# A one-hot ramp read from PSUM, and the third edge chunk's numbers and places loaded in the attention

**Profiler page.** The page is one execution under the profiler, slowest core; times in us unless marked ns, Lnnn a source line. Parts: engine busy times, 40 slices in busy tenths (PEclk is TensorE's granted clock), DMA queues, the critical chain, the costliest instruction groups (busy, mean ns, idle before and its releaser), DMA issues. The chain is left out here.

```text
span 3472.6 us, 56883 instructions
## 1 busy us (share of the span) xinstructions
PE 1976.0 (57%) x17472; PEld 1461.5 (42%) x17472; DVE 1922.6 (55%) x4516; ACT 932.5 (27%) x2108; POOL 1614.4 (46%) x1655
## 2 busy tenths in 40 slices
PE   6655556555655555534255667645555555654487
PEld 5544444344444444423223556534444444554222
DVE  7475555555555555533232222236565666987899
ACT  1133333333333333323112111000010110117544
POOL 1316555555655566644664545556565665000000
PEclk9776565555555566556565798766666766885699
DMA  7931111111111111127221112223333333334000
GB/s 249 318 100 29 27 28 29 27 28 27 29 28 27 29 28 28 29 76 246 51 56 33 43 37 43 55 64 103 94 92 94 101 101 86 118 113 160 0 0 10
DMA packets 423538, 246.23 MB, mean 71 GB/s; under 512 B 372239, under 2 KB 372624, under 8 KB 423300
## 3 DMA queue, kind: packets, MB, share of 16 engines
q10 hardware_dynamic: 92754, 129.50, 11.3%
q1 hardware_dynamic: 279479, 56.61, 8.3%
q0 software_dynamic: 51232, 59.13, 6.1%
HBM read 136.21 MB, written 108.93 MB: 71 GB/s over the span
## 5 line engine op out<-in xcount | busy, mean ns | idle before, releaser
L183 POOL DMA_INDIRECT sorted_edges<-r_load,r_to x800 | 823.0, 1029 | 589.6 <-issue 355.7
L175 POOL DMA_INDIRECT hsrc<-h,edges x800 | 770.3, 963 | 636.4 <-issue 225.2
L1024 PE MATMUL ps<-hot,lo 125*128 125x400 bf16 (+2 forms) x1000 | 267.4, 448 | 383.4 <-remote 360.3
L1024 PEld LDWEIGHTS ps<-hot,lo 125*128 125x128 bf16 x1000 | 130.0, 135 | 483.3 <-issue 459.2
L862 DVE TENSOR_TENSOR prod<-ps,at 125x256 f32<-125x256 f32 x200 | 75.6, 420 | 393.3 <-remote 331.8
L1564 ACT ACTIVATE w_work<-w_work 128x384 f32<-128x384 f32 (+1 forms) x160 | 85.8, 536 | 693.5 <-DVE w_work L1765 534.0
L929 ACT ACTIVATE lo<-ramp,edges 125x128 bf16<-125x128 int16 x808 | 246.9, 388 | 89.9 <-issue 82.6
L1418 PE MATMUL ps<-R 128*128 128x64 bf16 x3000 | 161.8, 221 | 185.5 <-DVE R L1754 137.8
L1009 PE MATMUL ps<-rwin,hT 64*125 64x64 f32 x1600 | 165.5, 369 | 120.4 <-issue 85.3
L1418 PEld LDWEIGHTS ps<-R 128*128 128x128 bf16 x3000 | 137.3, 116 | 203.2 <-DVE R L1754 153.1
L1009 PEld LDWEIGHTS ps<-rwin,hT 64*125 64x125 f32 x1600 | 150.1, 276 | 163.3 <-issue 134.0
(11 more groups left out here) (402 smaller groups left out, 3897.8 us busy)
## 6 DMA issues: line engine op xcount, KB each, us to landing
w_work<-sorted_edges ACTq DMA_DIRECT2D x42, 1000.0 KB
r_load<-in_edge_attr_dram SPq DMA_DIRECT2D x80, 312.5 KB
sorted_edges<-A ACTq DMA_DIRECT2D x10, 2000.0 KB
A<-counts SPq DMA_DIRECT2D x12, 1600.0 KB, 19.7
counts<-A ACTq DMA_DIRECT2D x4, 4000.0 KB, 33.3
sorted_edges<-A ACTq DMA_DIRECT2D x15, 1000.0 KB
hsrc<-h,edges POOLq DMA_INDIRECT x800
sorted_edges<-r_load,r_to POOLq DMA_INDIRECT x800
```

Source lines behind the costliest of these rows:

```text
L175: g.indirect_dma_start(out=S.hsrc[:, s, t, :], out_offset=None, in_=S.h0[:, :], in_offset=bass.IndirectOffsetOnAxis(ap=S.edge.bitcast(I32) ...
L183: g.indirect_dma_start(out=S.sorted, out_offset=bass.IndirectOffsetOnAxis(ap=S.to[:, hf, t:t + 1], axis=0), in_=S.load[:, hf, t, :], in_of ...
L1024: mm = pe.matmul(S.ps[:, at0 + c0:at0 + c1], lo[0:TP, odd, t, :], hot[0:TP, t, c0 - k0:c1 - k0], start=(t == FIRST[k]), stop=False, skip_g ...
```

**Old kernel.**

- median of three runs: 3489.77 us (3487.99 to 3496.33)
- profiled execution: 3474.26 us, span 3472.6 us
- TensorE granted clock, mean: 0.677 of full speed
- PE, DVE, ACT, POOL busy: 57%, 55%, 27%, 46% of the span
- attention ends, symmetrising begins: about 1550 us
- edge loop: about 2350 to 2940 us

**Task.**

```python
# layer 0, attention over edges
score = einsum('ehd,ehd->eh', Q[src], K[dst]) / 8
m = V[src] * softmax(score, axis=1)[:, :, None]
h_new = segment_sum(m, dst)              # then @ Wo, + h, layer norm
# layer 1, two Chebyshev convolutions: products with the graph's 3125 x 3125 matrix
# layer 2, over edges again
message = relu(node_feats[edge_index[1]] + edge_feats)
message_reduce = segment_sum(message, edge_index[0])
h = (1 + eps) * node_feats + message_reduce   # then a two-layer MLP
# layer 3: graph attention over the same edges
```

**Change tried.**

1. `attend`: SyncE issues the loads of the attention's items (all but the last) ahead of the loads of chunk 0. Behind those it loads the node numbers of all of chunk 2 into a new buffer `num2`, and its places into `to2`.
2. `spread`: for chunk 2 only the features are loaded there. GpSimd copies the node numbers from `num2` into the rows of each half, and takes the places from `to2`.
3. Edge loop: the ramp with which `lo` is compared is written once by TensorE into free columns of two PSUM banks, and VectorE reads it there.

```diff
+AHEAD2 = 2
-def scatter_half(S, g, hf, after):
+def scatter_half(S, g, hf, to, after):
     for t in range(HALF):
-        g.indirect_dma_start(... IndirectOffsetOnAxis(ap=S.to[:, hf, t:t + 1], axis=0),
+        g.indirect_dma_start(... IndirectOffsetOnAxis(ap=to[:, t:t + 1], axis=0),
...
+def bring_features(I, S, sp, c, hf):
+    sp.dma_start(S.load[0:TP, hf, :, 0:D],
+                 I["edge_attr_64"][bass.ds(c * CE, CE), :].rearrange("(p t) f -> p t f", t=TC)[:, hf * HALF:(hf + 1) * HALF, :]
+                 ).then_inc(S.landed[hf], 16)
...
+            with sp.Fori(0, n - 1) as j:
+                for s in range(Q):
+                    begin(j * Q + Q + s, s)
             sp.wait_ge(S.padded, 1)
             for hf in range(2):
                 bring_half(nc, I, S, sp, 0, hf)
-            with sp.Fori(0, n - 1) as j:
-                for s in range(Q):
-                    begin(j * Q + Q + s, s)
+            sp.dma_start(S.num2[0:TP, :, :], S.pairs[AHEAD2 * CE:(AHEAD2 + 1) * CE, :].rearrange("(p t) k -> p t k", t=TC)).then_inc(S.known, 16)
+            sp.dma_start(S.to2[:, :], S.pos[:, AHEAD2 * TC:(AHEAD2 + 1) * TC]).then_inc(S.known, 16)
...
-            for c in range(1, FEW):
-                both(c)
+            both(1, lambda c, hf: bring_features(I, S, sp, c, hf))
...
+            def known(hf):
+                g.wait_ge(S.landed[hf], AHEAD2 * 48 + 16)
+                g.sem_inc(qr["carrier"], 1)
+                g.tensor_copy(load[0:TP, hf, :, D:D + 2], S.num2[0:TP, hf * HALF:(hf + 1) * HALF, :]).then_inc(qr["numbered"], 1)
+                g.wait_ge(qr["numbered"], hf + 1)
+                g.sem_inc(qr["carrier"], 1)
+                scatter_half(S, g, hf, S.to2[:, hf * HALF:(hf + 1) * HALF], lambda hf, r: None)
...
+    rampP = [S.bank[2 + k][:, WIDE // 2:WIDE // 2 + P // 2].bitcast(BF16) for k in range(2)]
...
+            for k in range(2):
+                pe.transpose(rampP[k], place1.to_broadcast([P, P]), S.identb[:, :])
...
-                        v.tensor_tensor(lo[:, k, 0:m, :], ramp1b.unsqueeze(1).to_broadcast([P, m, P]),
+                        v.tensor_tensor(lo[:, k, 0:m, :], rampP[k].unsqueeze(1).to_broadcast([P, m, P]),
                                         over(slo[:, s, cols], [P, m, P]), ALU.is_equal).then_inc(qm["lo"], 1)
```

More of the change, by code:

```diff
@@ L177, in gather @@
                              ).then_inc(S.got[s], 16)
-def scatter_half(S, g, hf, after):
+def scatter_half(S, g, hf, to, after):
     for t in range(HALF):
-        g.indirect_dma_start(out=S.sorted, out_offset=bass.IndirectOffsetOnAxis(ap=S.to[:, hf, t:t + 1], axis=0),
+        g.indirect_dma_start(out=S.sorted, out_offset=bass.IndirectOffsetOnAxis(ap=to[:, t:t + 1], axis=0),
                              in_=S.load[:, hf, t, :], in_offset=None).then_inc(S.sc[hf][t // RUN], 16)
@@ L710, in bring_half @@
     by_edge = "(p t) f -> p t f"
-    sp.dma_start(S.load[0:TP, hf, :, 0:D], I["edge_attr_64"][bass.ds(c * CE, CE), :].rearrange(by_edge, t=TC)[:, part, :]
-                 ).then_inc(S.landed[hf], 16)
+    bring_features(I, S, sp, c, hf)
     with nc.allow_non_contiguous_dma(reason="two node numbers behind each row of features"):
@@ L813, in _ @@
                 g.wait_ge(S.landed[hf], 48)
-                scatter_half(S, g, hf, pace)
+                scatter_half(S, g, hf, S.to[:, hf, :], pace)
         @block.vector
@@ L1124, in spread @@
     pidxI = view(6675, 6676).bitcast(I32)
+    place1 = pidx[:, 1:2].bitcast(BF16)[:, 0:1]
+    rampP = [S.bank[2 + k][:, WIDE // 2:WIDE // 2 + P // 2].bitcast(BF16) for k in range(2)]
     q = {n: sem("t_" + n) for n in (
@@ L1131, in spread @@
     cl = {n: sem("k_" + n) for n in ("tp", "xt", "y", "t", "y1", "yfree", "hi", "r", "mid", "lo", "out", "wd")}
-    qr = {n: sem("r_" + n) for n in ("ready", "carrier", "pace")}
+    qr = {n: sem("r_" + n) for n in ("ready", "carrier", "pace", "numbered")}
     qm = {n: sem("m_" + n) for n in (
@@ L1165, in _, with both @@
             sp.dma_start(T0, S.h0.rearrange("(b p) f -> p b f", p=P)).then_inc(q["h"], 16)
-            def both(c):
+            def both(c, bring=lambda c, hf: bring_half(nc, I, S, sp, c, hf)):
                 for hf in range(2):
@@ L1172, in both @@
                     sp.sem_inc(qr["ready"], 1)
-                    bring_half(nc, I, S, sp, c + 1, hf)
+                    bring(c + 1, hf)
             sp.sem_inc(qr["ready"], 2)
-            for c in range(1, FEW):
-                both(c)
+            assert FEW == AHEAD2
+            both(1, lambda c, hf: bring_features(I, S, sp, c, hf))
             sp.wait_ge(q["pads"], 1)
@@ L1221, in _ @@
             g.wait_ge(S.tail, 16)
+            FIRST = 1
             def half(c, hf, after):
-                g.wait_ge(S.landed[hf], c * 48 + 48)
+                g.wait_ge(S.landed[hf], c * 48 + (48 if c is FIRST else 16))
                 g.sem_inc(qr["carrier"], 1)
[L1226 to L1230, removed]
+                scatter_half(S, g, hf, S.to[:, hf, :], after)
+            def known(hf):
[5 more added lines that the diff above has]
+                scatter_half(S, g, hf, S.to2[:, hf * HALF:(hf + 1) * HALF], lambda hf, r: None)
+            assert LEAD == AHEAD2 + 1
+            for hf in range(2):
+                half(FIRST, hf, lambda hf, r: None)
+            g.wait_ge(S.known, 32)
+            g.sem_inc(qr["carrier"], 1)
+            for hf in range(2):
+                known(hf)
             with g.Fori(LEAD, C2) as c:
@@ L1734, in _ @@
             own.step(v.tensor_copy(pidx[:, 0:1], pidxI))
+            own.step(v.tensor_scalar(place1, pidx[:, 0:1], 1.0, None, ALU.add))
             v.sem_inc(qm["const"], 1)
@@ L2229, in build @@
         S.back = [nc.alloc_semaphore(f"back{k}") for k in range(-(-NB // TAKE))]
+        S.known = nc.alloc_semaphore("known")
         S.landed = [nc.alloc_semaphore(f"landed{hf}") for hf in range(2)]
@@ L2251, in build @@
             S.to = sb_in(loads)("r_to", [P, 2, HALF], I32)
+            S.num2 = sb_in(loads)("r_num", [P, TC, 2], F32)
+            S.to2 = sb_in(loads)("r_to2", [P, TC], I32)
             S.hpw = S.R[0:D, :]
```

**Effect.**

| | before | after |
|---|---|---|
| median of 27 runs | 3488.07 us (3470.13 to 3502.22) | 3506.24 us (3482.07 to 3520.94) |
| span of the profiled execution | 3472.6 us | 3507.8 us |
| TensorE granted clock, mean | 0.677 | 0.673 |
| GpSimd busy, mean of a scatter | 46%, 1029 ns | 46%, 985 ns |
| edge loop, first to last item begun | 2347.0 to 3095.0 us, 748.0 us | 2338.4 to 3130.4 us, 792.0 us |

The edge loop before ran to its last item at 3095.0 us; the 2940 us in the table ahead of the prediction is about where GpSimd's scatters end (the last begins at 2937.01 us).

What follows compares the result with a forecast made beforehand. The kernel was taken as a chain of stages, the change worth what it moves in the stretch after the attention and the edge loop. 3489.8 less 12 gave 3478 us, range 3448 to 3503.

Steps and rivals of the forecast that it cites:

- the term for the ramp: Edge loop: the comparison reading the ramp from PSUM takes as long as before; 0 to 3 us gained by shorter indirect issues.
- The loads: After the attention: third chunk's numbers and places loaded earlier, so its scatter starts 20 to 30 us earlier, not 37.
- the congested stretch: Symmetrising stage, where copies wait during the scatter backlog: moving 25 us of scatters ahead gains 12 us, after slower copies earlier.
- The order of the items: Attention: issuing its items' loads first costs nothing, since SyncE finished the first chunk's loads well before needing the next item.
- The other side: Symmetrising stage: scatters stall transposes by 25 us and give back half, ending at about 3502 us; slower had chance 0.15.

**Why the prediction was wrong.**

The prediction was a gain of 12 us, to 3478 us; measured were 18 us of loss (3488.07 to 3506.24 us, ratio 1.0046).

**The main cause.** The one-hot comparison of the edge loop used to read two operands from SBUF, and while it ran it held up GpSimd's scatters, the small indirect DMAs that bring the edges into order: one that began 0.1 to 0.7 us into a comparison took 1.46 us instead of 0.97. With the ramp in PSUM such a scatter takes 0.96 us. The scatters of a run then follow one another with fewer breaks, and TensorE, whose matmuls come out haltingly from about the fourth scatter of an unbroken run on, falls behind: an item takes 22.9 us instead of 21.3 to 21.9, and VectorE waits for it. With the ramp moved alone the kernel took 3568.67 us against 3544.32 before (ratio 1.0069); with the ramp written to PSUM but not read it was level (1.0003). One pause of 0.65 us more in every run of five scatters, with the ramp still in PSUM, brought the kernel to 0.9787 of the kernel before. Shown are that the read costs, that the comparison held GpSimd and no longer does, and that breaks between scatters free TensorE; behind a scatter that the comparison had stretched, too, TensorE waited less (32 to 43% of the time against 36 to 54%, in three kernels). The read itself costs nothing: an item without scatters took 13.1 us with the ramp in either place. That the lost holds are the whole of the loss is argued from sizes: 0.05 to 0.09 us less per scatter cost 24 us, 0.13 us more gave back about 100 us, 66 of them in the edge loop.

**The step that failed** was the term for the ramp: "0 to 3 us, by shorter indirect issues on GpSimd", booked as a gain. The comparison did stay as long as it was (984 ns on average over both its widths, before and after), as read from a neighbouring instruction with an operand in PSUM, and the scatters did get shorter. But I took GpSimd as off the path and so its speed as harmless, and had the rows to know better: the timeline before shows items of 13.1 us where nothing is scattered and of about 21 us where it is. With 12.5 scatters beside an item, some 8 us of each item went with the scatters, and anything that changes them had to be priced by that. (Not all of it is waiting: beside the scatters TensorE's granted clock was 0.64 and it was busy 11.3 us per item, behind them 0.88 and 8.3 us.) The measured size of the term is a loss of 24 us.

**The loads.** I expected the scatters of the third edge chunk to start 20 to 30 us earlier, because its node numbers and places no longer had to be loaded while the counts were being written, and the congested stretch behind to give back 12 us. The scatters started 11.2 us earlier, 8.5 of them because the attention had ended earlier; GpSimd's pause went from 37.2 to 34.6 us. The two small loads were not what held it: without them it waited for the chunk's features to land, about until the writes of the counts were over, and SyncE was held for 22.9 and 20.3 us by the features and the next load instead. The congested stretch did not shorten either; its two longest waits were 21.7 and 21.0 us before, 21.0 and 22.4 after. From the end of the attention to the start of the edge loop it took 796.9 us before and 796.8 after: nothing was won there. With the loads moved alone the kernel was still 0.27% faster (3532.61 us against 3544.32). In those profiles the gain is there when the attention ends: 8.5 us earlier than before in the first pair, and on the other chip at 1583.4 us, against 1599.9 and 1606.1 us in the two kernels without the moved loads. So the sum I gave to this part, 12 us, was right by luck, and its reason was wrong.

**The order of the items.** I said that issuing the loads of the attention's items first costs nothing because SyncE was free in time. The attention became faster by 8.5 us or more. In its loop GpSimd's gathers had a median of 958 ns instead of 947, so here too a slower GpSimd stands beside a faster stage, but no run separated the order of the items from the preloading, and why the attention gained stays open.

**The other side.** The strongest way to a slower kernel was named as scatters that stall the transposes of the symmetrising stage, which ended at about 3502 us. That scatters stall TensorE was what struck, but in the edge loop and by way of the ramp. The range ended at 3503 us and missed 3506.24; that the rival's time comes near is chance.

**What to carry to other kernels.**

An engine that is off the critical path can still slow the one that is on it, and a wait that one engine imposes on another may be what keeps the second from slowing a third: before a contention is removed, look at what runs fast only while it lasts. Compare the same loop with and without the other engine's work, as the items behind the last scatter allow here (13.1 us against 21 to 23); if they differ much, the spacing of that work is the first thing to try. Spacing has its own limit: with a pause behind every scatter the stages ahead of the loop became 250 us shorter, but the scatters themselves then set the time of the loop, and the kernel was 1.2 to 1.9% slower. Here a single pause in each run of five scatters moved the time by over four times as much as the change did (2.1% against 0.46%).

**What the runs showed of the hardware.**

- Indirect scatters of GpSimd at 0.30 us behind one another (one in 1.27 us) bring TensorE into waits for nothing the profile shows: 0 to 14% of the time beside the first two of an unbroken run, 43 to 73% from the sixth on, in the five kernels without added pauses. At 0.94 us behind one another (one in 1.91 us) items took 13.1 us, as without scatters. Which resource the two share no run here shows. The waits don't follow the single scatter: within a pause of 0.95 us TensorE was still in them 53% of the time.
- A VectorE comparison with two SBUF operands (0.95 us) stretches a scatter that begins while it runs, from 0.97 to at most 1.84 us, the more the sooner after its start the scatter begins; one with one operand in PSUM leaves such a scatter at 0.96 to 0.97 us, at the same duration of its own.
- Clearing 8 numbers on GpSimd takes 0.12 us, but with the wait for its semaphore it moved the next scatter back by 0.64 us.
